# Attention heads packed two to a 32-row group, and score products in quarter tiles, in a three-stage perceiver kernel

**Profile.** How to read it: one execution, slowest core, us unless ns; L and a number is a source line. 1 busy time by engine, 2 the same in 40 slices (tenths; PEclk the granted TensorE clock), 3 DMA queues, 4 the chain that set the end, 5 groups by cost and what they waited for, 6 DMA issues and landing times.

```text
span 5277.5 us, 98720 instructions
## 1 busy us (share of the span) xinstructions
PE 4457.5 (84%) x37090; PEld 2916.9 (55%) x37090; DVE 2622.7 (50%) x7943; ACT 1636.5 (31%) x4164; POOL 127.5 (2%) x234
## 2 busy tenths in 40 slices
PE   5799999999999999999667878888888888888885
PEld 2455555555555555555445655555555555555554
DVE  1333333333333333333345546666666666666666
ACT  1232222222222222222122233333333333333332
POOL 0000000000000000000000000000000000000000
PEclk9899999999999999999889987777777777777786
DMA  3100000000000000000120010000000000000000
GB/s 83 23 11 12 7 11 12 7 11 12 7 11 12 7 11 12 7 11 8 48 50 28 26 33 16 16 16 15 15 16 16 16 16 10 16 16 16 16 16 8
DMA packets 125025, 92.15 MB, mean 17 GB/s; under 512 B 34816, under 2 KB 124208, under 8 KB 124464
## 3 DMA queue, kind: packets, MB, share of 16 engines
q1 hardware_dynamic: 124976, 91.50, 6.5%
HBM read 70.46 MB, written 12.60 MB: 16 GB/s over the span
## 4 chain that ended last, share of the span: by engine, by line
issue 92%; PE 3%; POOL 2%; SPq 1%; DVE 1%; ACT 1%; DMA 0%; POOLq 0%; ACTq 0%; DVEq 0%
PE banks L1120 1%; SPq L477 1%; PE banks L772 1%; POOL rstd L685 0%; POOL c_rstd L712 0%; POOL rstd L689 0%; PE banks L1003 0%; POOL rstd L708 0%; PE banks L1046 0%; PE banks L1112 0%; PE banks L1072 0%; POOL b_rstd L701 0%; PE banks L1199 0%; ACT probs L1549 0%; DMA avg_inv<-in_L_attn_variance_ema 0%
## 5 line engine op out<-in xcount | busy, mean ns | idle before, releaser
L772 PE MATMUL banks<-cT,wkv 128*128 128x512 f32 x1024 | 510.8, 621 | 5.6 <-ACT kT L1393 4.8
L772 PE MATMUL banks<-wkv,cT 128*128 128x512 f32 x1024 | 479.8, 601 | 9.8 <-ACT oT L1393 7.7
L1412 ACT ACTIVATE probs<-banks,neg_max 128x256 f32<-128x256 f32 x512 | 237.8, 469 | 610.2 <-DVE neg_max L1731 610.0
L1738 DVE COPY probsT<-banks 128x512 f32<-128x512 f32 x256 | 176.9, 691 | 382.8 <-PE banks L838 382.8
L1393 ACT ACTIVATE v<-banks 128x512 f32<-128x512 f32 x192 | 114.6, 597 | 699.5 <-PE banks L772 536.2
L828 PE MATMUL banks<-kT,qT 64*64 64x256 f32 (+1 forms) x2048 | 329.1, 409 | 0.8 <-DVE cT L1708 0.8
L1731 DVE TENSOR_REDUCE neg_max<-banks 128x2 f32<-128x512 f32 x256 | 177.0, 691 | 297.4 <-PE banks L828 297.4
L772 PEld LDWEIGHTS banks<-cT,wkv 128*128 128x128 f32 x1024 | 174.4, 190 | 231.6 <-issue 219.4
L772 PEld LDWEIGHTS banks<-wkv,cT 128*128 128x128 f32 x1024 | 182.0, 190 | 177.8 <-issue 154.5
L1120 PE MATMUL banks<-ccT,wk 128*128 128x512 f32 x512 | 245.6, 613 | 28.6 <-ACT ccT L1528 25.1
L1549 ACT ACTIVATE probs<-probs,neg_max 128x256 f32<-128x256 f32 x512 | 252.6, 501 | 5.6 <-DVE neg_max L1994 5.6
(11 more groups left out here) (273 smaller groups left out, 7786.4 us busy)
## 6 DMA issues: line engine op xcount, KB each, us to landing
c_in<-in_ctx SPq DMA_DIRECT2D x32, 512.0 KB, 3.7
cc_in<-in_ctx SPq DMA_DIRECT2D x32, 512.0 KB, 3.9
barred<-late_bar SPq DMA_DIRECT2D x128, 64.0 KB, 2.1
x_in<-in_x SPq DMA_DIRECT2D x32, 128.0 KB, 2.0
x_after_a<-x_out SPq DMA_DIRECT2D x32, 128.0 KB, 1.7
f<-in_L_ffn_f SPq DMA_DIRECT2D x1, 4096.0 KB, 12.7
f<-in_L_ffn_f SPq DMA_DIRECT2D x2, 2048.0 KB, 23.7
xb_in<-x_after_a SPq DMA_DIRECT2D x32, 128.0 KB, 2.0
```

What stands on the lines that cost most here:

```text
L772: last = pe.matmul(bank[:, cols], lhs(h), rhs(h), start=h == 0, stop=h == DH - 1)
L1412: last = act.activation(probs[:, i % 2, hh, :], s_ps[:, i % 2, hh, :], ACT.Exp, bias=neg_max[:, n:n + 1], accum_out=row_sum[:, n:n + 1])
L1738: dve.tensor_copy(probsT[:, i % 2].rearrange("p a b c -> p (a b c)"), pT_ps)\
```

**Starting point.**

| what | value |
|---|---|
| median of three runs | 5282.03 us (5279.54 to 5282.47) |
| profiled execution | 5279.25 us, span 5277.5 us |
| busy over the span | PE 84%, PE weight loads 55%, DVE 50%, ACT 31% |
| 200 to 1200 us (phase A) | PE busy 932.04 us of 1000, granted clock 0.96 |
| 2900 to 4000 us (phase C) | PE busy 895.47 us of 1100, DVE 681.63, granted clock 0.81 |
| 4000 to 5200 us (phase C) | PE busy 980.82 us of 1200, DVE 805.02, granted clock 0.79 |
| 400 to 2300 us | 24 rounds of phase A, 79 us each |
| 3000 to 5100 us | 30 rounds of phase C, 70 us each |
| doubled values of phase C, in 3000 to 5100 us | twice 480 matmuls, 128x256 each, 85.8 us each |

**Task.**

```python
# layer 0
x = x + cross_attention(layernorm(x), ctx)   # 16 heads of 64
x = x + self_attention(layernorm(x))         # 16 heads of 16, and one learned "void" key per head
x = x + mixture_of_experts(layernorm(x))
# layer 1
x = x + cross_attention(layernorm(x), ctx)   # 16 heads of 16, relative position bias
x = x + self_attention(layernorm(x))         # 16 heads of 16, rotary, gated values and output,
                                             # low-scored keys barred per query and head
x = x + linear(layernorm(x))
```

**Change tried.**

- Two heads lie in the 32 rows: 16 rows each, nothing padded. Keys take two tiles instead of four. Queries are computed in two tiles, and the mover writes each twice, once multiplied by 1 for even and 0 for odd heads and once the other way round, so that they still take four tiles in SBUF. This holds for both self attentions and the cross attention of phase C.
- The values of the self attentions are computed in each half of the output rows for the heads of that half alone: 128 columns instead of 256, and the halves take turns.
- No product writes all 128 rows first. A semaphore increment on PE (`settled`) stands ahead of each group of quarter tiles instead.
- The order of phase C loses two of four steps that make the next round's keys, and one of two fills of rotary queries and keys.

```diff
@@ phase A, PE @@
-                            toks = own_rows_of(b, first=b == hh == 0)
+                            toks = slice(b * SQ, (b + 1) * SQ)
                             last = pe.matmul(s_ps[toks, i % 2, hh, :], qT[rows, i, toks],
                                              kT[rows, i, b * SK:(b + 1) * SK], start=True, stop=True)
...
-                        fill(side, products([(tile(t), lambda h, t=t: wqk_pad[:, h, qk, t].rearrange("p j c -> p (j c)"),
-                                              lambda h: xn1T[:, h, :]) for t in range(T)]))
+                        fill(side, products([(tile(k), lambda h, k=k: wqk1[:, h, qk, tile(k)], lambda h: xn1T[:, h, :])
+                                             for k in range(K2)]))
...
-                        for half in range(2):
-                            for b in range(BPR):
-                                for h in range(DH):
-                                    last = pe.matmul(bank[half * SQ:(half + 1) * SQ, b * D:(b + 1) * D],
-                                                     xn1T[:, h, b * SQ:(b + 1) * SQ], wv1[:, h, :], start=h == 0, stop=h == DH - 1)
+                        for b in range(BPR):
+                            for h in range(DH):
+                                for n in range(N2):
+                                    last = pe.matmul(bank[n * SQ:(n + 1) * SQ, b * HALF:(b + 1) * HALF],
+                                                     xn1T[:, h, b * SQ:(b + 1) * SQ],
+                                                     wv1[:, h, :].rearrange("p (a n c) -> p n a c", n=N2, c=HD)[:, n],
+                                                     start=h == 0, stop=h == DH - 1)
...
+            def settled():
+                pe.sem_inc(tiles_released, 1)
@@ phase C, PE @@
-                    fill(("left", "right")[t % 2], product(lambda h: wk2[:, h, t].rearrange("p j c -> p (j c)"),
-                                                           lambda h: ccT[:, h, :], slice(0, CT * P)))
+                    fill(("left", "right")[t], product(lambda h: wk2[:, h, t * P:(t + 1) * P], lambda h: ccT[:, h, :],
+                                                       slice(0, CT * P)))
...
-                    for n in range(2):
-                        fill("head_left", transposes(qk_pad[:, n].rearrange("p t j c -> p (t j c)"), T))
+                    fill("head_left", transposes(qk_rope[:, :, :].rearrange("p h c -> p (h c)"), 2 * K2))
...
-                    for step, t in ((next_keys, 0), (next_keys, 1), (transposed_probs, 0),
-                                    (scores, 2), (next_keys, 2), (outputs, 0), (transposed_probs, 1),
-                                    (scores, 3), (next_keys, 3), (outputs, 1), (transposed_probs, 2),
+                    for step, t in ((next_keys, 0), (transposed_probs, 0),
+                                    (scores, 2), (outputs, 0), (transposed_probs, 1),
+                                    (scores, 3), (next_keys, 1), (outputs, 1), (transposed_probs, 2),
@@ phase C, ACT @@
+                def by_parity(dst, src, scale):
+                    for n in range(N2):
+                        last = act.activation(dst.rearrange("p (k n) q -> p n k q", n=N2)[:, n],
+                                              src.rearrange("p (k q) -> p k q", k=K2), ACT.Copy, scale=scale[:, n:n + 1])
+                    return last
```

More of the change, by code:

```diff
@@ L26 @@
 T = H // J
+N2 = HS // HD
+K2 = T // N2
+HALF = D // N2
 EPS = 1e-5
@@ L62, in at, with head_of, head_cols, half_cols @@
         return r * self.per + (k + self.head + self.early)
+def head_of(j, t):
+    return (t // N2) * (J * N2) + j * N2 + t % N2
+def head_cols(j, t):
+    return slice(head_of(j, t) * HD, (head_of(j, t) + 1) * HD)
+def half_cols(j, t):
+    a = (t // N2) * J + j
+    return slice(a * HD, (a + 1) * HD)
 def bc(ap, axis, n):
@@ L181, in perceiver_kernel @@
         q1T = A("q1T", [T, P])
[L182 to L183 removed]
+        k1T = A("k1T", [K2, P])
+        v1 = A("v1", [BPR, HALF])
         m1 = A("m1", [H])
@@ L498, in _ @@
             load_a(wo0[:, :, :], halves(L0x["w_out"]))
-            sp.wait_ge(a_pads_zeroed, 2)
-            for h in range(DH):
-                for qk in range(2):
-                    load_a(wqk_pad[:, h, qk].rearrange("p t j c -> p (t j) c")[:, :, 0:HD],
-                           halves(L0a["w_qkv"])[:, h, qk * D:(qk + 1) * D].rearrange("p (n c) -> p n c", c=HD))
+            for qk in range(2):
+                load_a(wqk1[:, :, qk, :], halves(L0a["w_qkv"])[:, :, qk * D:(qk + 1) * D])
+            sp.wait_ge(a_pads_zeroed, 1)
             load_a(wv1[:, :, :], halves(L0a["w_qkv"])[:, :, 2 * D:3 * D])
@@ L509, in _ @@
                 for t in range(T):
-                    load_a(void_k[HS * j:HS * j + HD, t, j, t:t + 1],
-                           L0a["void_k"][0, J * t + j, 0, :].rearrange("(c a) -> c a", a=1))
+                    row = HS * j + HD * (t % N2)
+                    load_a(void_k[row:row + HD, t, j, t:t + 1],
+                           L0a["void_k"][0, head_of(j, t), 0, :].rearrange("(c a) -> c a", a=1))
+            per_tile = H // K2
+            for i in range(per_tile):
                 for dst, src in ((trace, L0a["attention_trace"]), (tfac, L0a["temperature_factor"])):
-                    load_a(dst[HS * j:HS * j + HS, :],
-                           src.rearrange("(t j) a b -> j (t a b)", j=J)[j].partition_broadcast(HS),
+                    load_a(dst[HD * i:HD * (i + 1), :],
+                           src.rearrange("(k i) a b -> i (k a b)", i=per_tile)[i].partition_broadcast(HD),
                            allow_slow_non_contiguous=True)
+            load_a(parity[:, :], consts["parity"])
+            load_a(parity_scaled[:, :], consts["parity_scaled"])
             def load_c(dst, src, **how):
@@ L524, in _ @@
             load(bucket_sb, consts["bucket_of_distance"], c_small_loaded)
[L525 to L529, removed]
+            for k in range(SIDES):
+                load(head_gate[k * SQ:(k + 1) * SQ, :], L1a["head_bias"][k * HK:(k + 1) * HK].partition_broadcast(SQ),
+                     c_small_loaded)
             load(avg_inv[:, :], L1a["variance_ema"].partition_broadcast(P), c_small_loaded)
@@ L543, in _ @@
             load_a_x(1)
[L544 to L548, removed]
+            for dst, src in ((wq2, L1x["wq"]), (wk2, L1x["wk"]), (wv2, L1x["wv"]), (wo2, L1x["wo"]), (w_iw, L1a["W_Iw"]), (wv3, L1a["W_v"]), (wgv3, L1a["W_gv"]),
                              (wgo3, L1a["W_go"]), (wo3, L1a["W_o"])):
@@ L911, in own_scores @@
                                 toks = slice(b * SQ, (b + 1) * SQ)
-                                pe.matmul(s1_ps[toks, j, t, :], q1T[rows, t, toks], k1T[rows, t, toks], start=True, stop=True)
+                                pe.matmul(s1_ps[toks, j, t, :], q1T[rows, t, toks], k1T[rows, t // N2, toks], start=True, stop=True)
                     def void(bank):
@@ L931, in own_outputs @@
                             rows = slice((t % 2) * SQ, (t % 2 + 1) * SQ)
-                            h = J * t + j
                             for b in range(BPR):
-                                toks = own_rows_of(b, first=j == t == b == 0)
-                                last = pe.matmul(o1_ps[toks, t % 2, h * HD:(h + 1) * HD],
+                                toks = slice(b * SQ, (b + 1) * SQ)
+                                last = pe.matmul(o1_ps[toks, t % 2, head_cols(j, t)],
                                                  p1T[rows, 2 * j + t // 2, toks],
-                                                 v1[rows, b, h * HD:(h + 1) * HD], start=True, stop=True)
+                                                 v1[rows, b, half_cols(j, t)], start=True, stop=True)
                     last.then_inc(o1_made.sem, 1)
@@ L1164, in queries @@
                     moved("left")
-                    fill("right", products([(lambda h, t=t: wq2[:, h, t].rearrange("p j c -> p (j c)"), lambda h: xn2T[:, h, :],
-                                             slice(t * P, (t + 1) * P)) for t in range(T)]))
+                    fill("right", products([(lambda h, k=k: wq2[:, h, k * P:(k + 1) * P], lambda h: xn2T[:, h, :],
+                                             slice(k * P, (k + 1) * P)) for k in range(K2)]))
                 def scores(t):
@@ L1250, in head_gates, with by_parity @@
                     fill("head_left", product(lambda h: cxnT[:, h, :], lambda h: wgo3[:, h, :], slice(0, D)))
-                def twice(w):
+                def by_parity(w):
                     def make(bank):
[L1255 to L1259, removed]
+                        for b in range(BPR):
+                            for h in range(DH):
+                                for n in range(N2):
+                                    last = pe.matmul(bank[n * SQ:(n + 1) * SQ, b * HALF:(b + 1) * HALF],
+                                                     cxnT[:, h, b * SQ:(b + 1) * SQ],
```

(51 more changed lines are left out.)

175 lines of the change are left out of this document (91 added, 84 removed).

**Outcome.** New time over old: 0.9378, so faster.

The changed kernel takes 4955.49 us (median of four runs, 4953.38 to 4960.95) beside 5282.25 us for the kernel before on the same chip. The ratio is 0.9378, with a 95% interval from 0.9366 to 0.9390: 327 us less. The profiled execution took 4955.55 us, its span 4953.7 us.

The account below looks back on a forecast made before the run. The prediction took phase A as bound by the matmul engine (PE), 93% busy, and phase C as a chain between PE, ACT and DVE. 5282 - 240 (phase A) - 145 (phase C) - 5 (start-up) gave about 4890 us, range 4800 to 5010.

Parts of the forecast that it names:

- the first score product of each head pair in phase A: Phase A: products taking both output halves let nothing run beside them; four quarters save 5 us a round.
- The self queries and keys of phase A: Phase A: halving these products saves half their time, 1.9 us a round.
- The narrow self values of phase A: Phase A: narrow values in alternating halves save 1.5 to 2 of 2.9 us a round.
- The nine increments: Phase A: semaphore increments ahead of quarter tiles cost an estimated 0.5 us a round.
- The way to the other side: Increments drain PE over 1 us per head pair, phase C gives all back: about 5320 us; slower given 0.03.
- the term for the keys' matmuls: Phase C: PE sheds 4.0 us a round, mostly time it then waited anyway; 1.5 us counted as saved.
- 1 us taken off for the clock: Phase C: an engine that idles more is granted less clock, costing 1 us a round.
- The values of phase C: Phase C: PE sheds 3 to 4 of 5.7 us; gate values, holding up ACT and DVE, count some 1.5 us.
- the queries: Phase C: on the way to the first scores; 1.9 us a round counts nearly whole, less one ACT instruction.
- the rotary fill: Phase C: dropping the second fill of rotary rows saves about 0.8 us a round.
- the 5 forecast for the start: Start-up: plain weight loads give perhaps 5 us.

**Why the prediction was right, and where its terms were off.**

**The direction and most of the size held.** I forecast 4890 us within 4800 to 5010; the kernel took 4955.49 us, 327 us less instead of 392. Single terms were off by more than the sum was, and in both phases their errors cancelled in part; that much was luck.

**The main cause is the first score product of each head pair in phase A.** It no longer takes both output halves. With that product alone made wide again the changed kernel took 5106.89 us: 151 of the 327 us. Before, eight instructions of a pair took 1.28 us with one wide product; now they take 0.66 us as four quarters that run together. The estimate of 0.7 us came from the smaller score tiles of phase C, 16 instructions in 0.69 us (eight products of two instructions, which the forecast called sixteen products), and was right to 0.04 us. Of the 5 us a round that I counted, 151 / 32 = 4.7 reached the time.

**The self queries and keys of phase A lie on the path, as forecast, and are worth more than their own time.** I counted 1.9 us a round, the half of their products. Doubling them again costs 96 us, 3 us a round: 1.8 of their own, and 1.1 because the queries of the next round, further on, take 393 ns each against 345 (granted clock over the phase 0.93 against 0.95). Why the slow stretch comes to lie further over them is not shown.

**The narrow self values of phase A were the wrong term.** I took 1.5 to 2 us a round for them, since PE, 93% busy, bounds phase A. It does not bound it there. Between a fill of cross-attention values that DVE copies and the self-attention exponentials, DVE works off a chain of two norms for the next tokens (in one round until 1038.0 us, with the scores ready at 1035.1), and PE waits for what follows it. The narrow values took 1.76 us off PE, and the wait grew from 1.6 to 3.4 us a round. With the values wide again, and in their old order, the kernel took 4934.62 us, 21 us less than with them narrow. In the longer wait the clock fell: the transposes behind it went from 279 to 365 ns, and the granted clock there is 0.50 in a round that was looked at. So the saving was not just nothing, it was a loss. That a stretch is 93% busy does not tell which wait ends a particular saving.

**The nine increments cost nothing that can be seen.** I took off 0.5 us a round for them, an estimate that no row stood behind. Four quarter products with an increment ahead of them are followed by the next instruction 0.59 us after their start, and PE does not idle ahead of them. The way to the other side, that each increment would drain the pipeline for over 1 us, is ruled out by that.

**In phase C the term for the keys' matmuls had the wrong sign.** I counted 1.5 us a round for the keys, with 1 us taken off for the clock. The measured gain of phase C is 3.3 us a round instead of 4.5. With two dummy products put where the two tiles of keys had been, the kernel took 4894.19 us, 61 us less than without them, 2.0 us for each of the 30 rounds that have them. The kernel before took 67.3 us for a round of phase C, the changed one 64.0 and the one with the dummies 62.0 (means of 31), so the rest of the change gained 5.3. One of the two places is a wait, which the kernel before had filled with keys. Without them PE waits 5.5 us a round for the probabilities instead of 3.8, the granted clock over phase C is 0.74 instead of 0.79, and unchanged instructions on the chain between PE and ACT are slower: the transposes of the probabilities 354 ns instead of 280, the score products 589 instead of 459. With both dummies the clock is 0.81 and they take 282 and 466 ns. I had seen the clock as a cost, and sized it at 1 us; but the matmuls themselves had been no cost at all. The dummies put back PE's part of the keys alone: ACT also moves two key tiles instead of four (1.2 us a round instead of 2.4), and what that is worth was not measured.

**One dummy alone gained nothing** (4956.52 us). It stood in the first wait and made the loop faster, 12.4 us instead of 14.2 from the first transposes to the last, and the low clock then fell on the products after the loop (1060 ns against 912 for the one with w_qk). With the second dummy the loop takes 13.3 us and the stretch behind it is shorter. The clock must be looked at over the whole round. Why two dummies pay and one doesn't is not settled beyond that: the granted clock was 0.76 with one and 0.81 with two, the second was not tried alone, and no run held the work fixed and changed only the clock.

The Trainium skill, "TensorE: Matmul & The Clock Gate", section "What's actually happening", says that the gate sets the clock by how busy PE has been of late. That agrees with phase C, where dummy work raised the granted clock from 0.74 to 0.81. It agrees less well with phase A, where doubled queries and keys came with a lower one (0.93 against 0.95): where the work stands matters too.

**The values of phase C** were sized about right. I counted 1.5 us a round for the gate's product, which holds up ACT and behind it DVE; both products wide again cost 39 us, 1.2 us a round. The wait behind them takes up the value's product: it shrinks from 123.5 to 67.9 us in 29 rounds, 1.9 us a round.

**The sum as it came out.** In phase A 6.6 us a round (forecast 7.5). The three terms measured alone give 4.7 + 3.0 - 0.7 = 7.0, so 0.4 us is left open; the narrow values came out 2.4 us below what I counted, and the queries and keys (1.1 above) and the increments (0.5 above) made up for much of that. In phase C 3.3 us a round (forecast 4.5): the keys and the clock, counted at 0.5 together, came out at -2.0, and the queries, the values and the rotary fill, counted at 4.0 together, at 5.3 with the shorter moves of ACT in it. Of these only the values were undone alone; the queries and the rotary fill were not. For 32 rounds that makes 211 us of the 240 forecast and 106 of the 145; the 7 us that are left of the span's 324 stand beside the 5 forecast for the start.

**What to carry to other kernels.**

A matmul that takes more of the array than it needs can cost more than its own time, since nothing ran beside it here; a listing that keeps the forms apart shows it as one row with an odd tile. Before you count a saving of PE work, find the next wait of PE behind it: if its releaser doesn't depend on the saved work, the saving ends there. And work that stood in a wait was free here, and taking it out lowered the clock for what came behind it, so compare the mean duration of unchanged instructions and the granted clock before and after each cut.

**What the runs showed of the hardware that was not expected.**

- More PE work made the kernel faster in two places: 3.8 us a round of dummy products in phase C took 61 us off (granted clock 0.74 to 0.81), and 1.76 us a round of wider values in phase A took 21 us off (0.95 to 0.97; the order of the halves changed with it).
- The same 128x128 transposes of e took 279 ns each in the kernel before and 427 ns when all of them fell in a slow stretch (mean of 188 in the kernel with doubled queries and keys; granted clock 0.50 in one such stretch); the product with w_qk ranged from 797 to 1060 ns between kernels that differ only ahead of it.
- Four score products on the four quarters of the array, 8 instructions of 402 ns each, took 0.66 us; with the first of them on two quarters they took 1.28 us.
